# Merging five engine streams with other durations, and giving short causal score rows one PSUM bank instead of two

## The edit

Three things change together. The durations in the table of `merge` are replaced (`max` of a conv row 1.13 for 1.15, `block` of ffn 0.48 for 0.44, `exps` 0.49 for 0.57, `transpose_mix` 0.51 for 1.0, `variance` 1.8 for 0.4, and so on), and the flat 0.06 us from the end of one item to the start of an item that needs it becomes a delay by the engine that ends: 0.27 for TensorE, 0.19 ScalarE, 0.18 VectorE, 0.14 GpSimd, 0.1 SyncE. The two score buffers become one tensor of four banks: a causal row of at most 512 keys (tiles 0 to 3 of an attn head) takes one bank, any other row the pair 0, 1 or the pair 2, 3. A row waits for the last user of each bank that it takes. No instruction that computes is added or removed.

```diff
-    "block": 0.22, "tile": 0.44, "values": 0.46, "turn": 0.4, "max_rows": 0.5, "transpose_mix": 1.0, "project": 0.9,
...
+    "turn": 0.29, "max_rows": 0.56, "transpose_mix": 0.51, "project": 0.98, "centre": 0.98, "variance": 1.8, "scale": 0.98,
...
+AFTER = {"pe": 0.27, "act": 0.19, "dve": 0.18, "pool": 0.14, "sp": 0.1}
...
+def banks_of(b, u):
+    return 1 if b.kind == "attn" and u < TILES // 2 else 2
...
-    buffers, buffer_of, out = [("start", None), ("start", None)], {}, {}
+    banks, out = [("start", None)] * 4, {}
...
+    def choose(of, u):
+        sets = [(n,) for n in range(4)] if banks_of(of, u) == 1 else [(0, 1), (2, 3)]
+        return min(sets, key=lambda ns: (max(done.get(banks[n][0], 1e9) for n in ns), -max(done.get(banks[n ^ 1][0], 1e9) for n in ns)))
...
         if name == "tile":
-            at = min((done.get(k, 1e9), i) for i, (k, _) in enumerate(buffers))
-            return [key("fetch", of, 0), buffers[at[1]][0]]
+            return [key("fetch", of, 0)] + [banks[n][0] for n in choose(of, u)]
...
-            t = max(t, done[k] + 0.06)
+            t = max(t, done[k])
...
-        done[k] = free[e] + LATE.get(name, 0.0)
+        done[k] = free[e] + LATE.get(name, AFTER[e])
...
-        score = [ctx.enter_context(nc.psum_tensor(f"score{n}", [P, 2, HALF], F32)) for n in range(2)]
+        score = ctx.enter_context(nc.psum_tensor("score", [P, 4, HALF], F32))
...
-                n, old = BUFFER[b.g, u]
-                dst, ready = score[n], f_ready if b.kind == "ffn" else x_ready
-                if old is not None:
-                    other, tile = old
+                n, olds = BUFFER[b.g, u]
+                dst, ready = score[:, n:n + banks_of(b, u), :], f_ready if b.kind == "ffn" else x_ready
+                for other, tile in olds:
```

More of the change, by code:

```diff
@@ L388 @@
 LASTS = {
-    "block": 0.22, "tile": 0.44, "values": 0.46, "turn": 0.4, "max_rows": 0.5, "transpose_mix": 1.0, "project": 0.9,
[L390 to L397, removed]
+    "turn": 0.29, "max_rows": 0.56, "transpose_mix": 0.51, "project": 0.98, "centre": 0.98, "variance": 1.8, "scale": 0.98,
+    "group": 0.1, "project_q": 0.95, "project_k": 0.95, "project_v": 1.02,
+    "mask": 0.95, "copy": 0.95, "head_done": 0.28, "rows_out": 0.18, "maxrow": 1.04, "mix_out": 0.49, "residual": 0.57,
+    "group_out": 1.1, "centred_out": 0.98, "variance_out": 0.15, "scale_out": 0.49, "convolve_own": 3.2, "q_out": 0.57,
+    "k_out": 0.57, "v_out": 0.49, "q_upper": 0.95, "k_upper": 0.95, "q_middle": 0.95, "k_middle": 0.95,
+    "a": 1.14, "b": 1.2, "c": 1.14, "d": 1.2, "fold": 0.9, "channel_moments": 2.0, "group_variance": 0.5, "group_scale": 0.7,
+    "invert": 1.8, "normalise": 0.37, "negate": 0.95, "halve": 2.6, "residual_added": 1.23, "convolve_others": 4.9,
+    "variance_eps": 0.33, "rsqrt": 1.75, "gn_rsqrt": 0.6, "diagonals": 1.9, "rescale": 1.24, "q_rest": 2.1, "q_lower": 2.1,
+    "k_rest": 2.1, "k_lower": 2.1, "fetch": 0.12, "store_q": 0.2, "store_k": 0.2, "store": 0.1, "load": 0.1,
 }
+AFTER = {"pe": 0.27, "act": 0.19, "dve": 0.18, "pool": 0.14, "sp": 0.1}
 LATE = {"fetch": 3.2, "store_q": 4.0, "store_k": 4.0, "load": 3.0, "store": 3.0}
@@ L566, in length @@
         if name == "block":
-            return 0.22 if of.kind == "conv" else 0.44 if of.kind == "ffn" else 0.26 - 0.05 * (u % 4) * (n == 0)
+            return 0.25 if of.kind == "conv" else 0.48 if of.kind == "ffn" else 0.22
         if name == "exps":
-            return 0.57 if of.kind != "attn" or (u < 4 and n) else 0.2 + 0.09 * (4 - u % 4)
+            return 0.49 if of.kind != "attn" or (u < 4 and n) else 0.02 + 0.118 * (4 - u % 4)
         if name == "tile":
-            return 0.45 if of.kind != "attn" else 0.15 + 0.05 * u
+            return 0.46 if of.kind != "attn" else (0.18, 0.22, 0.26, 0.27, 0.35, 0.4, 0.44, 0.5)[u]
         if name == "values":
-            return 0.54 if of.kind != "attn" else 0.14 + 0.04 * (TILES - u)
+            return 0.58 if of.kind != "attn" else 0.06 + 0.5 * (TILES - u) / TILES
         if name == "max":
-            return 1.15 if of.kind == "conv" else 0.08 + 0.143 * (u + 1)
+            return 1.13 if of.kind == "conv" else 0.06 + 0.133 * (u + 1)
         return LASTS[name]
@@ L583, in start @@
                 return None
-            t = max(t, done[emptied[0]] + 0.06)
+            t = max(t, done[emptied[0]])
         for k in needs(name, of, u, n):
@@ L617, in merge @@
         if name == "tile":
-            b = min((done.get(k, 1e9), i) for i, (k, _) in enumerate(buffers))[1]
-            out[of.g, u] = (b, buffers[b][1])
+            ns = choose(of, u)
+            out[of.g, u] = (ns[0], sorted({banks[n][1] for n in ns} - {None}, key=lambda old: (old[0].g, old[1])))
             user = "b" if of.kind == "ffn" else "copy" if (of.g, u) in COPY_NUMBER else "max"
-            buffers[b] = (key(user, of, u), (of, u))
+            for n in ns:
+                banks[n] = (key(user, of, u), (of, u))
     return order, out, free
@@ L707, in program @@
         side_rows = side[:].bitcast(BF16)
-        flat = [s[:].rearrange("p a b -> p (a b)") for s in score]
+        flat = [score[:].rearrange("p a b -> p (a b)")[:, n * HALF:n * HALF + T] for n in range(3)]
+        flat.append(score[:, 3, :])
         consts_loaded = sem("consts_loaded")
```

## The computation

```python
x = _L0_conv_ref(x, ...)          # softmax over all 1024 keys, residual, / sqrt(2)
t = _to_tokens(x)
t = t + _L1_attn_ref(_ln_t(t), ...)   # scores = where(causal, -inf, q @ k.T / sqrt(16)); softmax
t = t + _L1_ffn_ref(_ln_t(t), ...)    # depthwise 3-tap convolution first, then:
#   logits = einsum('bmd,bpd->bmp', q * scale, k); _, idx = top_k(logits, 16)
#   attn = softmax(q * scale . k[idx]); out = attn @ v[idx]
x = _from_tokens(t, x)
```

## Where the time went without the edit

| | before |
|---|---|
| median of 3 runs | 3795.69 us (3791.31 to 3797.09) |
| profiled execution | 3789.72 us, span 3787.8 us |
| TensorE, matmul | 3179.5 us busy, 84% |
| VectorE | 3378.5 us, 89% |
| ScalarE | 2587.2 us, 68% |
| GpSimd | 905.2 us, 24% |
| mean granted TensorE clock | 0.892 |

### Its profile

How to read it: one execution, slowest core, us unless ns; L and a number is a source line. 1 busy time by engine, 2 the same in 40 slices (tenths; PEclk the granted TensorE clock), 3 DMA queues, 4 the chain that set the end, 5 groups by cost and what they waited for, 6 DMA issues and landing times. The chain is left out here.

```text
span 3787.8 us, 67730 instructions
## 1 busy us (share of the span) xinstructions
PE 3179.5 (84%) x26260; PEld 1367.0 (36%) x26260; DVE 3378.5 (89%) x4183; ACT 2587.2 (68%) x4385; POOL 905.2 (24%) x1198
## 2 busy tenths in 40 slices
PE   6999988998898888988889988888888777776564
PEld 2334333443344333433334433443334333332222
DVE  5756699999999999999999899999999899989996
ACT  4887776886677866777667766677667665565454
POOL 1242421431123311232113321133112321121001
PEclk9999999998899998999989989998889887767676
DMA  4121130210001210111001111011000110010000
GB/s 141 43 97 35 42 103 24 93 59 22 27 18 59 88 32 22 55 55 55 27 22 59 55 52 32 18 59 55 28 23 21 47 56 26 9 51 19 5 1 6
DMA packets 76302, 165.00 MB, mean 44 GB/s; under 512 B 8912, under 2 KB 9168, under 8 KB 75984
## 3 DMA queue, kind: packets, MB, share of 16 engines
q1 hardware_dynamic: 75264, 159.42, 12.5%
q10 hardware_dynamic: 720, 1.25, 0.1%
HBM read 80.94 MB, written 79.69 MB: 42 GB/s over the span
## 5 line engine op out<-in xcount | busy, mean ns | idle before, releaser
L947 ACT ACTIVATE p_exp<-score_t 128x512 f32<-128x512 f32 (+3 forms) x2816 | 1510.0, 569 | 518.5 <-PE score_t L1206 314.1
L1200 PE MATMUL score_t<-qstack,kstack 98*128 98x512 bf16 (+3 forms) x2816 | 1052.3, 392 | 163.5 <-issue 87.6
L1092 DVE TENSOR_REDUCE rowmax<-score 128x1 f32<-128x1024 f32 (+7 forms) x1024 | 1000.5, 980 | 203.3 <-PE score L1174 130.1
L1174 PE MATMUL score<-kstack,qstack 96*128 96x512 bf16 (+3 forms) x2816 | 900.3, 404 | 244.9 <-DVE picked L1103 146.3
L1219 PE MATMUL o_acc<-p_exp,v 128*17 128x256 f32 (+3 forms) x12288 | 862.4, 359 | 11.9 <-ACT p_exp L947 8.6
L1096 DVE MAX8 best<-score 128x8 f32<-128x1024 f32 x512 | 627.3, 1225 | 108.3 <-PE score L1174 107.0
L952 ACT ACTIVATE unpicked<-picked 128x1024 bf16<-128x1024 f32 x512 | 538.6, 1053 | 239.7 <-DVE picked L1111 238.7
L852 POOL TENSOR_TENSOR inv_sum<-rows,neg_one 128x8 f32<-128x8 f32 x192 | 318.4, 1658 | 1570.8 <-ACT rows L970 1570.8
L1107 DVE MAX8 next_best<-picked 128x8 f32<-128x1024 f32 x512 | 622.3, 1215 | 0.0
L1103 DVE MATCH_REPLACE8 picked<-best,score 128x1024 f32<-128x1024 f32 x512 | 621.5, 1214 | 0.3 <-issue 0.3
L1111 DVE MATCH_REPLACE8 picked<-next_best,picked 128x1024 f32<-128x1024 f32 x512 | 618.5, 1208 | 0.0
(11 more groups left out here) (98 smaller groups left out, 2019.6 us busy)
## 6 DMA issues: line engine op xcount, KB each, us to landing
qstack<-q_rows SPq DMA_DIRECT2D x192, 192.0 KB, 2.6
kstack<-k_rows SPq DMA_DIRECT2D x192, 192.0 KB, 2.8
q_rows<-qparts SPq DMA_DIRECT2D x24, 768.0 KB, 3.5
k_rows<-kparts SPq DMA_DIRECT2D x24, 768.0 KB, 3.3
q_rows<-qparts SPq DMA_DIRECT2D x24, 512.0 KB, 4.5
k_rows<-kparts SPq DMA_DIRECT2D x24, 512.0 KB, 4.2
q_rows<-qparts SPq DMA_DIRECT2D x24, 256.0 KB, 4.6
k_rows<-kparts SPq DMA_DIRECT2D x24, 256.0 KB, 4.4
```

Source lines behind the costliest of these rows:

```text
L947: nc.scalar.activation(p_exp[:, s % RING, half * HALF + lo:(half + 1) * HALF], score_t[:, u % 2, lo:HALF], ACT.Exp, scale=SCALE[b.kind]).t ...
L1092: nc.vector.reduce_max(rowmax[:, b.rank % 4, u:u + 1], flat[BUFFER[b.g, u][0]][:, 0:w], AX_X).then_inc(x_used, 1)
L1174: ins = nc.tensor.matmul(dst[:, half, 0:w], q, kstack[0:ROWS, to, half * HALF:half * HALF + w], start=True, stop=not masked)
L1200: ins = nc.tensor.matmul(dst[:, lo:HALF], k, qstack[0:ROWS_M, to, half * HALF + lo:(half + 1) * HALF], start=True, stop=not (diagonal or b ...
```

## Measured

The kernel now needs 4.2% less time.

The kernel takes 3636.44 us after the change (3631.77 to 3640.33, 4 runs) against 3796.06 us before (3791.31 to 3797.09, 4 runs): a ratio of 0.9581, 95% interval 0.9565 to 0.9598, or 160 us less. The forecast was 3746 us with a range of 3680 to 3808; the direction was right, the size is more than three times the 50 us forecast.

What follows compares the result with a forecast made beforehand. VectorE was taken to bound the kernel from about 600 us on, TensorE between 200 and 600; 45 us of score-row waits and 5 us early gave 3796 - 50 = 3746 us, range 3680 to 3808 with 8 chances in 10.

Steps and rivals of the forecast that it cites:

- VectorE sets the pace from the ffn heads on, its work stays, only its idle time can go: From about 600 us on VectorE is busy 373.75 of 400 us; its work stays, only idle time can go.
- The early stage, where TensorE is the limit, gives 5 us by a better order: Between 200 and 600 us TensorE is busy 384.42 of 400; at most some 16 us to find, 5 us expected.
- A third of the waits for score rows goes, 45 us: In the long middle, about a third of VectorE's 146 us of waits for score rows goes: 45 us.
- The waits for ScalarE's mask, 18.6 us in the middle, are no part of the gain: In the middle VectorE waits a further 18.6 us for ScalarE's mask; the 50 us gain counts none of it.
- TensorE is near 88% busy, and what is moved ahead delays something else: In the middle TensorE must still slip fills between blocks and values, so no more than the 50 us is gained.
- Rows come late partly because TensorE stands before a buffer that VectorE has not yet read, and single banks help for a quarter of the maxima: In the middle TensorE waits 87.6 us behind maxima for unread buffers; single banks help about a quarter of maximum rows.
- The greedy choice may make a worse order: Fills move behind blocks awaiting ScalarE; each of 421 middle ffn rows waits 0.12 us longer: 3846 us; slower 0.20.

## Looking back

### Why the prediction was right in its direction and far off in its size

The main cause: the order in which the five engines do their work is made by a simulation, and the simulation charged VectorE's passes too much time and the way of a result from one engine to the next too little. With VectorE's five durations replaced alone the kernel took 3684 us, with the delays between engines replaced alone 3699, with both and nothing else 3646 (ratio 0.9619, 0.9598 to 0.964); the whole change took 3636. The single banks gave nothing: without them the changed kernel took 3635 us, and with the old plan they cost 0.9%. The durations of the other engines gave nothing that is clear of the noise: added to VectorE's with the flat delay the kernel took 3696 us, and beside both corrections the rest of the new table stands for some 0.3%, with overlapping intervals.

What the two corrections do is seen at the fills of ffn rows. Over all 512 rows TensorE began the fill on average 1.13 us after VectorE had freed the buffer in the kernel before, 0.69 with VectorE's durations replaced alone, 0.69 with the delays alone, 0.51 with both and 0.51 after the whole change.

Point by point:

- *VectorE sets the pace from the ffn heads on, its work stays, only its idle time can go.* Right for the most part: idle time fell by 140.2 us. One thing was missed beside it. VectorE's busy time fell by 17.7 us with the same instructions. An instruction that follows without a wait starts before the one ahead of it has ended: in the timeline after, a maximum runs from 1432.83 for 1.22 us, and the next removal loads its values at 1433.96, 0.09 us before that end. A wait destroys that overlap as well. The durations of all VectorE instructions add up to 3602 us in both traces; 3605 instructions overlap the one ahead of them before, by 224 us in all, and 3798 after, by 241. This agrees with the Trainium skill, "Perfetto Trace Analysis", section "DVE / Act Engine Instruction (TENSOR_ADD, Activation, etc)", by which a profiled instruction ends with the acknowledgement of its writes, after the next one may have begun to fetch.
- *The early stage, where TensorE is the limit, gives 5 us by a better order.* About right in size (7.9 us), but by luck in the main: up to the first ffn row TensorE's idle time fell only from 31.8 to 30.7 us. The other 6.8 us are busy time of TensorE that went with nearly the same matmuls (3207 and 3204), at a granted clock of 0.99 before and 1.00 after.
- *A third of the waits for score rows goes, 45 us.* This is the step that failed, a term sized far too small. While VectorE has both ffn rows and maxima, the wait ahead of first searches fell from 106.8 to 21.7 us and those of the maxima from 49.2 to 37.2, so 97 of 156 us went. The share of one third had no row behind it. The plan's table would have given one. It charged 1.22 + 1.29 + 1.22 + 1.29 = 5.02 us for the four passes of an ffn row. In the trace before, one first search starts 4.65 us after another, with one pass of each of the other three kinds between them:

```profile
3501.93 1.22 DVE L1096 MAX8 best<-score 128x8 f32<-128x1024 f32 x1
...
3506.58 1.22 DVE L1096 MAX8 best<-score 128x8 f32<-128x1024 f32 x1
```

Over 512 ffn rows that is 512 x 0.37 = 189 us that the plan charged too much, an estimate of the error and not of the gain, which was 107 us with these durations replaced alone. TensorE, which follows the plan, filled the rows late. Both numbers could be read before the change was run. The delays were too short where it can be read most easily: first searches that VectorE stood waiting for began 0.64 us after the start of their fill in most cases and 0.77 us on average, where the old plan allowed 0.45 + 0.06 = 0.51 and the new one allows 0.46 + 0.27 = 0.73.

- *The waits for ScalarE's mask, 18.6 us in the middle, are no part of the gain.* Wrong. Over the whole span they fell from 33.8 to 2.1 us. ScalarE's order comes from the same plan; with VectorE's durations and the delays alone replaced this wait fell to 4.4 us, so it has the same cause. In the last stage, with ffn rows alone, this wait was 27.3 us and is 0.8; it is nearly the whole 29.2 us won there, a stage the sum left out.
- *TensorE is near 88% busy, and what is moved ahead delays something else.* Wrong as a limit. TensorE was idle for 608 us of the span before and for 532 after, and what the earlier fills pushed back did not make VectorE wait.
- *Rows come late partly because TensorE stands before a buffer that VectorE has not yet read, and single banks help for a quarter of the maxima.* Wrong: the single banks brought no gain in either pairing, and TensorE's waiting behind maxima in the middle rose from 87.6 to 114.4 us while VectorE's waits fell, so this waiting was not what held VectorE up. What was missing was a fill issued when its buffer came free. The Trainium skill, "Perfetto Trace Analysis", section "Matmul Optimizations", advises using all 8 PSUM banks for more instruction-level parallelism. Both kernels use all eight, four of them for score rows, so no run here shows what that advice is worth; dividing those four more finely gained nothing.
- *The greedy choice may make a worse order.* It did so with the single banks and the old times (3825 us), but not here. One order drawn anew with the same durations stayed at 3793 us, which speaks against luck of the draw, though it differs from the order before in only 585 of TensorE's 6600 places.

The two corrections overlap: alone they give 2.8% and 2.5%, together 3.8%. Both remove the same waits. Ahead of first searches and for masks together VectorE stood for 140.8 us before, 52.7 with its own durations replaced, 65.6 with the delays, 23.8 with both and 23.8 after the whole change. The gain is made up of some 97 us of waits for score rows, 32 for masks, 18 of overlap regained and 8 in the early stage. Two things stay open. A wholly different order made with the old durations and delays was not run. Nor was any single delay of the new table changed alone: which of the five matters is not known, and that the new one is nearer the trace is shown here for TensorE to VectorE only.

### What to carry to other kernels

Where a program's order comes from a simulated plan, check the plan's durations against the trace before looking for anything else: start to start, not start to end, for instructions that follow one another, and first on the engine that sets the pace. Here the engine that sets the pace ran faster than its plan and stood waiting for engines that kept to the plan: 8% too much on its main passes (5.02 for 4.65 us) cost some 3% of the time with the old delays, and 1.5% with the new ones. Try the parts of a change by themselves in both directions: here each of two parts alone brought more than half of the gain, and the visible part, the finer buffers, did nothing.

### What the runs showed of the hardware that was not expected

TensorE's granted clock was higher in most of the shorter runs, though the matmuls are the same 26260. Its mean was 0.875 in the slowest kernel (single banks with old times, span 3822.5 us), 0.892 before, 0.913 after (span 3629.9) and 0.918 with VectorE's durations and the delays alone (span 3641.5); TensorE's busy time fell by 81.5 us from before to after. It is lowest where TensorE idles most: 0.70 in the last stage before (296.73 of 487 us busy) and 0.74 after (291.57 of 458). The grants lie between the levels of 1.2 and 2.4 GHz as a mean over each stretch. How much of the gain the higher clock made, rather than followed from, these runs do not separate; in the last stage VectorE itself waited for TensorE for only 0.2 us before, but for ScalarE's masks for 27.3, and what a faster TensorE did for ScalarE there was not measured.
